# Edge attention of a graph layer: another order of ScalarE's and VectorE's work within each batch of edges

### Which function is being tuned?

```python
e = jax.nn.leaky_relu(concat_z @ W_att.T, negative_slope=0.01)[:, 0]
m = jax.ops.segment_max(e, edge_dst, num_segments=N)
e_exp = jnp.exp(e - m[edge_dst])
denom = jax.ops.segment_sum(e_exp, edge_dst, num_segments=N)
alpha = e_exp / denom[edge_dst]
agg = jax.ops.segment_sum(alpha[:, None] * z[edge_src], edge_dst, num_segments=N)
```

### Which lines change?

In each pass VectorE now accumulates, takes the larger exponentials of the batch before, makes the next mask, and only then takes the maxima of the batch's scores. ScalarE now takes the exponentials of the batch before first, and makes the masked tiles of the batch after them. The same instructions are issued, and TensorE's and GpSimd's orders stay.

```diff
@@ v_e1
                     v1_acc(v, b - 2, 0, blocks)
                     v1_acc(v, b - 2, 1, blocks)
-                if b < NB1:
-                    v1_max(v, b)
                 if 1 <= b <= NB1:
                     v1_prob(v, b - 1)
                 if b + 1 < NB1:
                     v1_far(v, b + 1)
+                if b < NB1:
+                    v1_max(v, b)
@@ a_e1
             for b in range(NB1 + 1):
+                if b >= 1:
+                    a1_exp(a, b - 1)
                 if b < NB1:
                     a1_scores(a, b)
                 if b >= 1:
-                    a1_exp(a, b - 1)
                     a1_turned(a, b - 1)
```

### Where does the old version spend its time?

One profiled execution on the slowest core, in us unless ns is written; L12 is line 12 of the kernel. 1 busy time (PEld: TensorE's weight loads), 2 busy tenths in 40 slices (PEclk: granted clock), 3 DMA queues, 4 the chain that ended last, 5 costly groups with the idle time before them and its releaser, 6 DMA issues.

```text
span 2971.3 us, 30388 instructions
## 1 busy us (share of the span) xinstructions
PE 1922.9 (65%) x8147; PEld 1480.2 (50%) x8147; DVE 1369.3 (46%) x2945; ACT 899.1 (30%) x2465; POOL 1915.2 (64%) x1882
## 2 busy tenths in 40 slices
PE   0588980177775555439990786667777656689960
PEld 0356760066653334427770453555555542678860
DVE  7645660157654442620006343566666668611108
ACT  0233320023322221202210342666666640123320
POOL 3777777677777777866766774777777741034430
PEclk6788995578787777559995788788888878589985
DMA  4110000244443332122311001333433450189962
GB/s 155 27 27 2 2 2 1 84 137 141 134 127 100 101 101 31 50 76 92 129 55 47 16 20 45 101 103 103 104 101 104 102 46 18 55 278 326 327 224 108
DMA packets 120067, 282.60 MB, mean 95 GB/s; under 512 B 49686, under 2 KB 61821, under 8 KB 110447
## 3 DMA queue, kind: packets, MB, share of 16 engines
q0 software_dynamic: 75328, 138.94, 18.5%
q1 hardware_dynamic: 43288, 135.52, 13.2%
q10 hardware_dynamic: 1300, 6.40, 0.5%
HBM read 246.60 MB, written 34.13 MB: 94 GB/s over the span
## 4 chain that ended last, share of the span: by engine, by line
PE 38%; POOL 22%; DVE 12%; DMA 11%; issue 11%; DVEq 3%; POOLq 2%; ACT 1%; SPq 0%; ACTq 0%; PEldq 0%
POOL slot L807 19%; PE bank L1881 8%; PE bank L874 6%; DMA SCR<-tab,slots 5%; PE bank L1386 4%; PE bank L1376 4%; PE bank L1869 3%; DMA SCR<-in_L_ffn_w 3%; POOL SCR L842 2%; PE bank L1976 2%; PE bank L1987 2%; POOLq L235 2%; PE bank L1590 2%; PE bank L1595 1%; DMA xnT<-hrow,idxX 1%
## 5 line engine op out<-in xcount | busy, mean ns | idle before, releaser
L807 POOL DMA_INDIRECT slot<-rec,place x782 | 819.8, 1048 | 293.3 <-issue 241.7
L1728 POOL DMA_INDIRECT SCR<-tab,slots x440 | 435.2, 989 | 165.5 <-issue 118.8
L842 POOL DMA_INDIRECT SCR<-tab,slots x416 | 434.8, 1045 | 133.8 <-issue 101.2
L874 PE MATMUL bank<-SCR 128*125 128x256 f32 x832 | 295.0, 516 | 321.5 <-DMA SCR<-tab,slots 291.5
L874 PEld LDWEIGHTS bank<-SCR 128*125 128x125 f32 x832 | 203.8, 258 | 403.0 <-issue 280.9
L890 DVE TENSOR_TENSOR AGG<-AGG,bank 125x256 f32 x416 | 175.3, 421 | 259.0 <-PE bank L874 232.0
L1881 PE MATMUL bank<-SCR,WD 128*125 128x258 f32 x880 | 265.5, 459 | 16.4 <-DVE AGG L1783 15.9
L862 ACT ACTIVATE SCR<-SCR,slots 128x125 f32<-128x125 bf16 x416 | 126.0, 386 | 378.2 <-DVE SCR L850 378.2
L1881 PEld LDWEIGHTS bank<-SCR,WD 128*125 128x125 f32 x880 | 193.4, 233 | 77.6 <-issue 29.6
L1869 PE MATMUL bank<-ident,WD 125*128 125x125 f32 x440 | 101.2, 401 | 167.4 <-DVE WD L1774 167.4
L1783 DVE SCALAR_TENSOR_TENSOR AGG<-AGG,SCR,bank 125x258 f32 x220 | 106.2, 483 | 175.8 <-PE bank L1881 174.3
(11 more groups left out here) (332 smaller groups left out, 3813.5 us busy)
## 6 DMA issues: line engine op xcount, KB each, us to landing
SCR<-in_L_ffn_w SPq DMA_DIRECT2D x80, 1024.0 KB, 7.7
SCR<-tab,slots POOLq DMA_INDIRECT x856, 2.8
slot<-rec,place POOLq DMA_INDIRECT x782, 2.1
XN<-in_edge_attr SPq DMA_DIRECT2D x48, 256.0 KB, 3.1
hrow<-XN SPq DMA_DIRECT2D x10, 625.0 KB
SCR<-yt ACTq DMA_DIRECT2D x10, 625.0 KB
tab<-SCR SPq DMA_DIRECT2D x25, 126.0 KB
X<-in_x SPq DMA_DIRECT2D x1, 3125.0 KB
```

The source lines that it names most:

```text
L807: p.indirect_dma_start(table, bass.IndirectOffsetOnAxis(ap=place[0:lanes, c:c + 1], axis=0), rec[0:lanes, c, :], None).then_inc(S(f"sent{q ...
L842: p.indirect_dma_start(g0[:, u, :], None, tab0, bass.IndirectOffsetOnAxis(ap=slots_[:, t, 1:2].bitcast(I32), axis=0)).then_inc(S(f"rows_in ...
L874: t.matmul(psum[2 + n % 4][0:R, 0:D], sel[:, n % RING0, :], g0[:, n % RING0, :], start=True, stop=True).then_inc(S("e0_sum"), 1)
L1728: p.indirect_dma_start(g1[:, t % (RING1 * TB), :], None, tab1, bass.IndirectOffsetOnAxis(ap=slots_[:, t, 1:2].bitcast(I32), axis=0)).then_ ...
```

### How fast was the old version?

| | us |
|---|---|
| time, median of 3 runs (2983.94 to 2989.35) | 2984.46 |
| profiled execution, its own time | 2973.07 |
| profiled execution, span | 2971.3 |
| PE busy in the span | 1922.9 (65%) |
| POOL (GpSimd) busy | 1915.2 (64%) |
| DVE (VectorE) busy | 1369.3 (46%) |
| ACT (ScalarE) busy | 899.1 (30%) |

### What was predicted before the run?

The prediction took GpSimd's gather issue as the bound, so a shorter compute loop stays mostly off the path; 3 us from collisions plus 5 us at the end take 8 us off 2984.5, giving 2976.5 us, range 2966 to 2988.

### What happened to the run time?

About level: a run takes 0.15% less time than it did.

The changed kernel takes 2981.62 us (median of 22 runs, 2975.38 to 2988.74) and the kernel before, run beside it, 2987.11 us (22 runs, 2978.83 to 2992.93). The ratio is 0.9985 with a 95% interval from 0.9978 to 0.9992: faster by about 4.5 us, between 2.4 and 6.6. The profiled execution took 2975.38 us, with a span of 2973.7 us.

The account below looks back on a forecast made before the run.

Parts of the forecast that it names:

- this bound: GpSimd's gather issue: 440 gathers in 567.6 us, 10.3 us per batch of eight; it does not get faster.
- one sign: GpSimd's pauses between gathers are the bare 0.30 us each (118.8 us in 390), so it never visibly waits for the ring.
- The shorter loop: Compute loop: 2.6 us of maxima overlap TensorE's turning back and summing; repeats in about 8.6 us, 1.6 us less per pass.
- the 10.26 us that the prediction read: Compute loop's repeat time before the change, 2118.01 less 2107.75, taken as the same pace as GpSimd's gathers.
- The 3 us off the collisions: Gathers stretched while VectorE makes the mask: collisions stay, perhaps at another phase, with 3 us taken off.
- The gather of 1.13 us: One mid-stage gather, against a median of 0.946 us, read as stretched while VectorE makes the mask.
- The gain at the end: After the wait for the last gathers, 32.4 us or some three passes no longer held back: 1.6 us each, 5 us.
- the scores that took 12.7 us: VectorE near the stage's end: 2407.90 plus 12.71, read as the wait for the last gathers, over at 2420.6.
- The prediction's 8 us off: Whole program: 3 us from collisions plus 5 us at the end, off 2984.5 us, faster by 0.27%.

### Why was the prediction right, and where it was not?

**The main cause.** The change made the loop of VectorE, ScalarE and TensorE 1.7 us shorter in each of 55 passes, some 90 us, and nearly all of it was lost because GpSimd's issue of the gathers (the indirect DMAs that fetch the rows of the sources, eight for a pass) sets the pace. With half of the gathers left out, the old order needs 10.43 us a pass and the new one 8.74, and the program 2974.5 and 2882.3 us. With all 440 gathers a pass is 10.41 us in both orders, and the program 4.5 us faster (ratio 0.9985, 0.9978 to 0.9992). The prediction had this bound right, from one sign: 440 gathers, each with the bare pause of 0.30 us behind the one before, and no longer wait.

**The shorter loop has the right size, in part by luck.** The prediction put the new loop at 8.6 us, because the maxima (2.6 us of VectorE's work, of which it counted 1.6 without a reason) would run beside TensorE's turning back and summing; 8.74 us was measured. What it did not name is the clock. With half of the gathers left out, TensorE's granted clock is 0.83 in the old order and 1.00 in the new one. In the old order TensorE is idle for 3.0 us in each pass before it turns the larger exponentials back (transposes them), and these eight matrix operations then take up to 1.93 us, at 1.2 GHz, in place of 1.02. By an estimate from those rows the old loop at 2.4 GHz throughout would take 8.8 to 9.0 us, so 1.4 to 1.6 of the 1.7 us go with the clock, and the overlap by itself is worth 0.1 to 0.3. No run had both orders at one clock, so this split is argued, not shown.

**Two coincident paces.** In the old order VectorE waited for no row between 1966 and 2380 us, and the gathers did not wait: both loops had 10.3 to 10.4 us (the 10.26 us that the prediction read is one pass; 40 passes average 10.41). The chain of waits gave the loop of the compute engines, and shortening it could at most bring the next one to light. In the changed kernel VectorE waits for gathered rows 66.4 us in place of 33.6.

**The 3 us off the collisions had the wrong sign.** The prediction took the gathers' stretch (some last up to 1.5 us in place of 0.95) for the work of one VectorE operation alone, the 0/1 mask, and, without a reason, took 3 us off for a better phase. Gathers take 567.6, 568.6 and 568.4 us in three traces with the old order in mid-stage, and 570.7, 570.1, 569.3 and 570.2 in four with the new one: about 2 us more. The step that failed was the cause: with the mask left out of the changed kernel, gathers still took 560.4 us and 34 of them were stretched, 32 beside the larger exponentials. Both are VectorE operations with two inputs in SBUF, and a gather issued during one ends 0.8 us after it. The gather of 1.13 us from which the mask was blamed ends 0.8 us after the larger exponentials, too.

**The gain at the end is near the forecast, for another reason.** The prediction read the scores that took 12.7 us as the wait for the last gathers, and took 1.6 us off each of the three passes behind it, 5 us. That stretch shrank from 32.4 to 28.6 us, by 3.8 us, and 2.8 of these come at once, in the first pass, where the maxima no longer stand ahead of the larger exponentials. The order at the end alone, in a kernel that is otherwise the old one, gave 29.4 us there and ratio 0.9990 (0.9979 to 1.0002); the new order everywhere but at the end left 33.1 us and ratio 1.0006 (0.9996 to 1.0017). What held those scores was GpSimd's addition of a bias to all rows, 13.67 us, issued behind its last gather. Without that instruction the longest scores took 0.24 us and the old order was 0.58% faster than before (0.9942, 0.9925 to 0.9959). The rows of before had the sign: an operation that takes 0.16 us elsewhere was itself 12.71 us long, where a wait for a semaphore stands in the idle time ahead of the operation (1.85 us here). What else ran in those microseconds had to be asked, and the instruction behind GpSimd's last gather answers.

**The sum.** The traces give 2 to 3 us more on gathers and about 4 us less at the end, 1.1 us net in the first pair, where 8 was forecast and 4.5 measured. The rest fits a race between the scores of the last batch but one and GpSimd's addition: in a second trace of the whole change these scores came 1.0 us ahead of the addition instead of 1.2 us behind, and the stage took 606.8 us in place of 614.0. The prediction's 8 us off is thus 1.8 times the measured gain, and the time lay in its range (2966 to 2988 us) by the range's width. With the addition left out of both orders, where there is no race, the new order's stage was 3.6 us shorter.

**What stays open.** The race was won in one of six traces that have the addition and all gathers, and that one is of the whole change; how often it is won in either order is not known. That it makes up the missing 3 us is argued, not shown. The interval of the gain (2.4 to 6.6 us) also leaves room for chance, since the unchanged rest of the program took between 2355.0 and 2369.4 us in these traces. Open too is why the last gathers land late: 2.8 us after their issue at the median, and up to 16.6 us at the end of the stage in the kernel before, so that there the rows' landing and not GpSimd's issue holds the scores.

### What carries over to other kernels?

Before shortening a loop, count the engine that feeds it: if its instructions follow one another at their bare pause all through a stage, a shorter loop ends in a wait for it, and what may still be won lies behind the feeder's last instruction. To learn what a reordering is worth by itself, halve the feed in both orders and compare passes, with TensorE's granted clock beside them: a reordering that takes an idle stretch from TensorE can gain by the clock what it seems to gain by overlap. When an operation of fixed size takes many times its usual duration, look for what another engine runs in the same microseconds, before putting it down to the wait in front of it.

### What was not expected of the hardware?

In these traces a VectorE operation with two inputs in SBUF did not run beside a GpSimd addition that reads SBUF: 128x8 scores took 12.71 us in place of 0.16 and ended with the addition, while accumulations with one input in a PSUM bank ran beside it in 0.48 us. The Trainium skill, page "SBUF — State Buffer", section "Who interferes with whom", says that a VectorE instruction with two SBUF inputs contends with a GpSimd instruction that reads SBUF. The trace agrees, with 12.71 us against 0.16.

An indirect DMA issued by GpSimd is held in a like way: here it lasts 0.946 us alone and up to 1.50 beside the larger exponentials or the mask, and ends 0.8 us after them. The same section tells of a probe in which `tensor_tensor` did not stall DMA, and infers that making descriptors needs the write side. The gathers here differ: up to 0.55 us of stall on each of some 60 of 440, about 20 us in the stage. What in such a gather waits, the reading of its indices or the making of its descriptors, was not shown.
